# Output tiles of a Mamba block: the gate one group behind the products, gated tiles turned in pairs in another PSUM bank

## What was changed

The gate of an output tile ("tail", now VectorE's alone) is put at the earliest in the group after the one in which the product ended. TensorE's turn is a unit of its own: once a step, in group 2, up to two gated tiles are turned into the two halves of one bank (MC in the steps up to 109, MU after), VectorE's additions follow, and the stores stand one group later. In the steps up to 109 a product begins only in group 3; in later ones there are six units a step in place of eight, and a slab of weights may be used 2 groups after its load in place of 3. In the steps after 109 three things move: the matmul that makes delta (and ScalarE's evacuation of it) goes behind the turn of du, the z projection goes behind the product with B of the next group, and SyncE's loads of group 3 go to the end of the step.

```diff
+def turn_bank(s):
+    return MC if s <= NSTEP - LEAD else MU          # NSTEP - LEAD is 109
...
-            return i in slab_at and self.G - slab_at[i] >= 3
+            return i in slab_at and self.G - slab_at[i] >= (2 if key[0] == "out" else 3)
...
         def post():
-            what = posts.pop(0)
-            put(*what)
-            if what[0] == "tail":
-                posts.append(("add",) + what[1:])
+            if posts and posts[0][0] < self.G:
+                what = posts.pop(0)[1]
+                put("tail", *what)
+                turns.append((self.G, what))
+        def turn_back():
+            bk = turn_bank(self.s)
+            here = [w for G, w in turns if G < self.G][:2]
+            del turns[:len(here)]
+            for h_, (c, dm, n, _) in enumerate(here):
+                put("turn", c, dm, n, bk, h_, len(here))
+                put("add", c, dm, n, bk, h_, len(here))
+                stores.append((c, dm, n))
...
-                while posts and state["bk"] == bk:
-                    post()
...
-            if part in (1, 2) and posts:
-                post()
...
-                while self.G - g0 < 4:
+                while self.G - g0 < 3:
...
+                    while self.s <= NSTEP - LEAD and self.g != 3:
+                        yield None
                     for part in range(4):
                         out_part(c, dm, part)
                         yield 3
-                    if self.s <= NSTEP - LEAD:
-                        yield None
-                        yield None
...
         def background(g):
+            if g == 2:
+                turn_back()
+            if g == 3:
+                while stores:
+                    put("store", *stores.pop(0))
+            post()
...
-            if state["unit"] == 3:
-                if s > NSTEP - LEAD or g % 2:
-                    state["unit"] = next(unit_it)
-            elif posts:
-                post()
+            if state["unit"] == 3 and (g % 2 if s > NSTEP - LEAD else g == 0):
+                state["unit"] = next(unit_it)
...
-            def turn_out(n, bk):
-                take(pe, bk, ("outT", n))
+            def turn_out(n, bk, h_=0, of=1):
+                if h_ == 0:
+                    take(pe, bk, ("outT", n))
+                else:
+                    turn["outT", n] = turn["outT", n - 1]
                 for q in range(4):
-                    tr = pe.transpose(out=bank(bk).bitcast(BF16)[:, q * P:(q + 1) * P],
+                    o = h_ * TC + q * P
+                    tr = pe.transpose(out=bank(bk).bitcast(BF16)[:, o:o + P],
                                       in_=ring(pst, n, 3)[:, q * P:(q + 1) * P], identity=ident[:])
-                tr.then_inc(full[bk], 1)
+                if h_ == of - 1:
+                    tr.then_inc(full[bk], 1)
...
-                if s + 2 < NSTEP:
+                late = s > NSTEP - LEAD
+                if s + 2 < NSTEP and not late:
                     delta_in(s + 2)
                 if more:
                     turn_du(s + 1, None)
                 times_b(G0 + 2)
                 total(s, "1")
                 units(s, 1)
+                if s + 2 < NSTEP and late:
+                    delta_in(s + 2)
...
-                if more:
+                if more and s <= NSTEP - LEAD:
                     project("z", s + 1, MU)
...
                 times_b(G0 + 4)
+                if more and s > NSTEP - LEAD:
+                    project("z", s + 1, MU)
                 units(s, 3)
...
                 sweep(s, "3")
-                units(s, 3)
+                if s <= NSTEP - LEAD:
+                    units(s, 3)
...
+                if s > NSTEP - LEAD:
+                    units(s, 3)
+                    if s + 1 < NSTEP:
+                        load_slab("z", s + 1)
```

More of the change, by code:

```diff
@@ L148, in _fill @@
         slab_at, slab_fin, qo_at, big_at, half_at = {}, set(), {}, {}, {}
-        drip, later, casts, act_evacs, silu_evacs, posts = [], [], [], [], [], []
+        drip, later, casts, act_evacs, silu_evacs, posts, turns, stores = ([] for _ in range(8))
         q_fin = set()
@@ L189, in post @@
         def post():
-            what = posts.pop(0)
-            put(*what)
-            if what[0] == "tail":
-                posts.append(("add",) + what[1:])
+            if posts and posts[0][0] < self.G:
[10 more added lines that the diff above has]
+                stores.append((c, dm, n))
         def out_part(c, dm, part):
             if part == 0:
-                bk = (MB, MC)[dm % 2] if self.s > NSTEP - LEAD else MB
-                while posts and state["bk"] == bk:
-                    post()
-                state["bk"] = bk
+                state["bk"] = (MB, MC)[dm % 2] if self.s > NSTEP - LEAD else MB
                 n = self.out_no[c, dm] = len(self.out_no)
@@ L204, in out_part @@
             put("out", c, dm, part, bk)
-            if part in (1, 2) and posts:
-                post()
             if part == 3:
                 slab_fin.add(SPOS["out", c, dm])
-                posts.append(("tail", c, dm, n, bk))
+                posts.append((self.G, (c, dm, n, bk)))
         def units():
@@ L394, in _fill @@
                 q_fill("fill")
-        assert not posts and not act_evacs and state["unit"] == "end"
+        assert not posts and not turns and not act_evacs and state["unit"] == "end"
 def build_program():
@@ L859, in units @@
                             mm.then_inc(full[bk], 1)
-                    elif what == "tail":
-                        c, dm, n, bk = v
-                        turn_out(n, bk)
+                    elif what == "turn":
+                        c, dm, n, bk, h_, of = v
+                        taken_out(pe, "out", c, dm)
+                        turn_out(n, bk, h_, of)
                     elif what == "half":
@@ L1245, in scalar_program @@
                     put_dbc(jd)
+                if s + 2 < NSTEP and late:
+                    delta_exp(s + 2)
                 if s + 2 < NSTEP:
@@ L1357, in cap, with out_add @@
                                   op0=ALU.min).then_inc(capped, 1)
-            def out_add(n, bk):
+            def out_add(n, bk, h_=0, of=1):
                 complete(dve, "outT", n)
@@ L1364, in out_add @@
                     dve.wait_ge(ld_x[n - 3 * NKD], x_turn(n - 3 * NKD) + 32)
-                dve.tensor_add(out=out_x(n), in0=bank(bk).bitcast(BF16)[:, 0:TC], in1=out_x(n)) \
-                    .then_inc(free[bk], 1)
+                op = dve.tensor_add(out=out_x(n),
+                                    in0=bank(bk).bitcast(BF16)[:, h_ * TC:(h_ + 1) * TC],
+                                    in1=out_x(n))
+                if h_ == of - 1:
+                    op.then_inc(free[bk], 1)
             def units(s, g):
@@ L1380, in units @@
                     elif what == "add":
-                        c, dm, n, bk = v
-                        out_add(n, bk)
+                        c, dm, n, bk, h_, of = v
+                        out_add(n, bk, h_, of)
             def total(s, slot):
@@ L1759, in load_half, with store_out @@
                              .rearrange("p k f -> p (k f)")).then_inc(ld_half[m % 4], 16)
-            def store_out(c, dm, n, bk):
+            def store_out(c, dm, n):
                 taken_out(sp, "outT", n)
@@ L1821, in units @@
                                      in_=x_view(c, dm)).then_inc(ld_gx[n % 3], 16)
-                    elif what == "add":
+                    elif what == "store":
                         store_out(*v)
@@ L1954, in sync_program @@
                     store_dg(j + 1, 2, 0)
-                if s + 1 < NSTEP:
+                if s + 1 < NSTEP and s <= NSTEP - LEAD:
                     load_slab("z", s + 1)
@@ L1979, in sync_program @@
                 if dm >= 1:
-                    store_out(0, dm - 1, 3 * NKD + dm - 1, None)
-            store_out(0, NKD - 1, 4 * NKD - 1, None)
+                    store_out(0, dm - 1, 3 * NKD + dm - 1)
+            store_out(0, NKD - 1, 4 * NKD - 1)
             for k in range(3):
```

## The computation

```python
xn  = _layernorm(x)                         # x: 8 x 2048 x 1024
fwd = _mamba(xn, ...)                       # scan over 2048 tokens, 2048 channels, 16 states
bwd = flip(_mamba(flip(xn), ...))
s   = concatenate([fwd, bwd], axis=-1) @ wproj.T + bproj
g   = _silu(_L0_ffn_ref(xn, W1, b1, W2, b2))    # ternary weights, 1024 -> 4096 -> 1024
return x + s * g
# in _mamba:
delta = softplus(dt @ wdt.T + bdt)
h = exp(delta_t * A) * h + (delta_t * u_t) * B_t     # every token
y = (h @ C_t + u * Dp) * silu(z);  return y @ wout.T
```

## Where the time went without the edit

| | |
|---|---|
| median of the runs | 3097.75 us |
| profiled execution, its own time | 3086.78 us |
| its span, slowest core | 3085.2 us (cores: 3047.8 to 3085.2) |
| VectorE busy | 2816.6 us, 91% |
| ScalarE busy | 2522.7 us, 82% |
| TensorE busy | 2473.1 us, 80% |
| GpSimd busy | 2365.6 us, 77% |
| the chain that ended last | TensorE 39%, ScalarE 24%, issue 12%, VectorE 9% |

### One profiled run, no edit

How to read it: one execution, slowest core, us unless ns; L and a number is a source line. 1 busy time by engine, 2 the same in 40 slices (tenths; PEclk the granted TensorE clock), 3 DMA queues, 4 the chain that set the end, 5 groups by cost and what they waited for, 6 DMA issues and landing times.

```text
span 3085.2 us, 55175 instructions; the slowest of 8 cores (3047.8 to 3085.2 us)
## 1 busy us (share of the span) xinstructions
PE 2473.1 (80%) x14504; PEld 1188.9 (39%) x14504; DVE 2816.6 (91%) x2037; ACT 2522.7 (82%) x4343; POOL 2365.6 (77%) x1746
## 2 busy tenths in 40 slices
PE   5466887888876778788888888888888887888986
PEld 2233333433433333344434433444444343443443
DVE  4689998899889999999999999999999998999886
ACT  3579998999989999888978898889888876666562
POOL 2369886887768888788888877888888876777663
PEclk9788998999987888899999999999999998998788
DMA  9659878776675645722243223432252433745334
GB/s 196 168 124 212 188 161 178 153 166 169 186 163 144 163 136 143 189 86 94 89 131 103 87 91 88 134 101 89 88 136 90 134 104 96 209 128 162 109 120 133
DMA packets 358989, 419.73 MB, mean 136 GB/s; under 512 B 104992, under 2 KB 279456, under 8 KB 347168
## 3 DMA queue, kind: packets, MB, share of 16 engines
q1 hardware_dynamic: 334944, 380.90, 42.6%
q0 software_dynamic: 22736, 34.90, 7.9%
q10 hardware_dynamic: 1008, 0.40, 0.1%
HBM read 381.49 MB, written 77.91 MB: 149 GB/s over the span
## 4 chain that ended last, share of the span: by engine, by line
PE 39%; ACT 24%; issue 12%; DVE 9%; SPq 5%; POOL 5%; DMA 4%; ACTq 1%; DVEq 0%; POOLq 0%
PE ps L681 9%; PE ps L804 7%; ACT ps L1110 6%; DVE hb L1332 6%; PE ps L856 6%; ACT hb L1110 4%; PE ps L830 4%; PE ps L841 3%; POOL hb L1557 3%; PE ps L766 3%; PE ps L711 2%; DVE hb L1343 2%; ACT L1110 2%; POOL hb L1533 2%; DMA wp_scr<-ev 1%
## 5 line engine op out<-in xcount | busy, mean ns | idle before, releaser
L1557 POOL TENSOR_TENSOR hb<-hb,Csl 128x1024 bf16<-128x1024 bf16 x512 | 1086.5, 2122 | 459.1 <-DVE hb L1343 440.1
L1332 DVE TENSOR_TENSOR_SCAN hb<-hb,ps 128x1024 bf16<-128x1024 bf16 x512 | 1159.0, 2264 | 79.6 <-PE ps L774 57.5
L1332 DVE TENSOR_TENSOR_SCAN hb<-ps,hb 128x1024 bf16<-128x1024 f32 x512 | 1168.8, 2283 | 31.7 <-ACT ps L1110 29.7
L1533 POOL TENSOR_TENSOR hb<-du,Bsl 128x1024 bf16<-128x1024 bf16 x512 | 1087.6, 2124 | 65.3 <-PE ps L804 55.7
L1110 ACT ACTIVATE hb<-delta,A_sb 128x512 bf16<-128x512 bf16 x1024 | 681.0, 715 | 166.3 <-PE ps L804 164.3
L804 PE MATMUL ps<-hb,ident 128*128 128x512 bf16 x2048 | 566.8, 402 | 180.3 <-POOL hb L1557 176.2
L1110 ACT ACTIVATE ps<-delta,A_sb 128x512 f32<-128x512 bf16 x1024 | 659.7, 676 | 37.4 <-DVE hb L1332 37.1
L681 PE MATMUL ps<-xn,win 128*128 128x512 bf16 x1920 | 501.4, 409 | 40.9 <-ACT duT L1047 34.6
L766 PE MATMUL ps<-Bsl,duT 128*128 128x128 bf16 x4096 | 335.9, 229 | 129.8 <-DVE hb L1332 112.0
L1343 DVE TENSOR_TENSOR hb<-hb,Csl 128x1024 bf16<-128x1024 bf16 x512 | 354.1, 692 | 35.7 <-ACT hcar L1118 34.5
L804 PEld LDWEIGHTS ps<-hb,ident 128*128 128x128 bf16 x2048 | 194.0, 101 | 459.6 <-issue 290.0
(11 more groups left out here) (108 smaller groups left out, 2533.5 us busy)
## 6 DMA issues: line engine op xcount, KB each, us to landing
win<-winq SPq DMA_DIRECT2D x208, 256.0 KB, 2.7
arena<-w1t_sl SPq DMA_DIRECT2D x64, 512.0 KB, 7.0
slab<-w1q SPq DMA_DIRECT2D x32, 1024.0 KB, 5.6
arena<-w2t_sl SPq DMA_DIRECT2D x64, 512.0 KB, 5.3
slab<-w2q SPq DMA_DIRECT2D x32, 1024.0 KB, 5.6
slab<-wp_scr SPq DMA_DIRECT2D x24, 1024.0 KB, 5.2
Csl<-bc_scr SPq DMA_DIRECT2D x32, 512.0 KB, 7.8
y_scr<-yb SPq DMA_DIRECT2D x128, 128.0 KB, 1.8
```

Of the source, the lines that this page charges most:

```text
L1332: dve.tensor_tensor_scan(out=h, data0=d0, data1=d1, initial=0.0, op0=ALU.mult, op1=ALU.add).then_inc(scanned, 1)
L1533: pool.tensor_mul(out=hb_half(G, 1).rearrange("p (n t) -> p n t", n=2), in0=ring(du, s, 2).unsqueeze(1).broadcast_to([P, 2, TC]), in1=bcas ...
L1557: pool.tensor_mul(out=hb_half(G, 0), in0=hb_half(G, 0), in1=ring5(Csl, q)[:, 0:1024]).then_inc(pc_done, 1)
```

## Expected

VectorE was taken to set the pace. Of its 44 us idle, 25 to 30 come back, with some 5 in the last steps: 30 to 35 us off a median of 3098, about 3064 us, range 3030 to 3092.

## Timing with the edit

The edit saved 0.88% of the run time.

The changed kernel took 3051.79 us (median of 12 runs, 3042.34 to 3188.12) against 3087.84 us before (12 runs, 3069.47 to 3229.29). The ratio is 0.9912, with a 95% interval of 0.9887 to 0.9938, about 27 us. The profiled execution has a span of 3049.8 us on its slowest core, core 2 (cores: 3015.1 to 3049.8). VectorE (2815.7 us), ScalarE (2524.3) and GpSimd (2370.3) are as busy as before. TensorE shows 2401.7 us where it showed 2473.1, but 260 of its 14504 matmuls are missing from this record, so the two are not compared.

A forecast was written before the change was run, and what follows sets the result against it.

The forecast's parts named there:

- 44 us of idle VectorE: Among the output tiles, 2495 to 2947 us: VectorE's idle time, of which 25 to 30 us were to come back.
- the two waits from which it drew the gain: Among the output tiles: TensorE idle 24.7 us for the gated tile and 25.2 us for ScalarE to empty delta's bank.
- VectorE sets the pace: Ahead of the output tiles: VectorE busy for 243 of 245 us, 20.9 us a step, so it bounds the kernel.
- 24 gates and 24 additions: Among the output tiles: VectorE's new work of 0.727 and 0.666 us each, 33 us, all kept by the change.
- The 5 us more in the last steps: Last steps, where du and delta are reordered too: some 5 us gained beyond the 25 to 30.
- TensorE's wait for the gated tile: Among the output tiles: 24.7 us of idle TensorE, removed by the gate a group behind and the turn's own bank.
- putting delta behind the turn of du: Late steps: takes away TensorE's 25.2 us of waiting for ScalarE to empty the bank that holds delta.
- The clock: TensorE's granted clock, 0.86 among the output tiles against 0.97 ahead, may rise a little if the gaps close.
- the products would pile up at the end: Last steps: thinner products pile up, VectorE waits for ScalarE in a shared bank; 2 us on 18 steps, 3110 us.

## Review

### Why the prediction was right, and where it was not

**The main cause.** TensorE no longer stands still in front of work that the next scan needs, once for VectorE's gate and once for VectorE's addition. 17.5 of the 27 us were made in three of the 128 steps, 107 to 109, which fell from 84.2 to 66.7 us. There TensorE stood twice a step: 3.1 us in group 0 for the gated tile, which it had to turn back, and 2.7 us in group 1 for the addition, which alone freed the PSUM bank of the next product. Behind that stood two of a product's four units, 16 matmuls that took 6.1 us, most of it at half the full clock, and then the u projection, so that VectorE waited 17.4 us in the three steps. With the addition moved ahead, so that only the wait for the bank was gone, they took 76.1 us. With both waits gone and the product's units where they had been, 72.2. With only the units moved out of group 1, which left the wait for the gate in group 2 and took most of the wait for the bank away, 67.8; with all of it 66.7.

**Which half of the change made the gain** is seen only over a longer stretch. From step 105 to 125 the whole change gains 25 us (508.1 to 483.3). With the product's units left in their old places it gains 23 (484.8), with the new places alone 3 (505.0). So it was the gate in a later group, the turn in another bank and the new order of delta, z and the loads in the steps after 109 that carried it (the last of these gains 6 by itself), and the new places for the most part moved time from one step to another. From step 126 on the kernel with the old places took 3.7 us more, so in all they are worth some 5 of 26 us. That kernel also holds other work in some later steps, so the 5 us can't be given to one edit.

**The time.** 3064 us was forecast, 3030 to 3092, and 3051.8 us measured; 30 to 35 us less were forecast and about 27 measured (ratio 0.9912, 0.9887 to 0.9938). Part of this is luck. The forecast started from 3098 us, the median of three runs, 10 us above the median of all twelve. Its 44 us of idle VectorE were those of the worst core, where a usual one had 38. And of the two waits from which it drew the gain one gave little and the dearest was not among them, so that errors of either sign stand in a sum that came out near.

**That VectorE sets the pace, that its 24 gates and 24 additions stay, and that only its idle time can be won back** held: they took 33 us before and 33 us after (17.5 and 15.6), and VectorE's idle time among the tiles fell from 44 to 14 us. Two different cores stand behind these two numbers, and the one before was the worst in the late steps. On the median core it fell from 38 to 14 us over steps 105 to 125, 24 us where 25 to 30 were forecast.

**The 5 us more in the last steps,** where delta and du are reordered too, came in nearly: steps 124 and 125 fell from 49.9 to 45.9 us, and the work from step 126 on from 85.4 to 84.7.

**That TensorE's wait for the gated tile is what the turn's new place removes** held, and its price depended on its place. Put back into the changed kernel in group 2, where two of the product's units no longer stand behind it, 7.5 us of it in three steps cost 2.9 us (69.6 against 66.7), about the time that VectorE itself then waits for the turn. What it cost in the late steps, where it was 19.1 us long, no run shows by itself.

**The step that failed: that putting delta behind the turn of du takes 25.2 us of TensorE's waits away and that much of the gain follows from it.** The waits went, the gain hardly came. With this order alone in the kernel before, 28.8 us of such waits closed in 16 late steps, but TensorE's wait for the gate grew from 19.1 to 27.0 us, and the steps fell by 6 us, from 380.3 to 374.2. With delta alone put first again in the changed kernel 31.6 us of such waits came back and cost 4 us in these steps and 2 behind them. These late steps had just 20 us of idle VectorE on a usual core, so there was little to win.

**The wait that the prediction left out.** It named the wait for the gate and the wait for ScalarE, and not that of the product for VectorE's addition in the same bank, only 8.2 us in three waits in the trace. For its length it was the dearest of those that were removed or put back alone: 8.1 us of standing, 8.1 us of time in the three steps (5.7 if the 2.4 us are taken off that the same edit cost in the two steps ahead of them). In a list by totals it stood below both of them, and an average of 24.8 us a step over the whole stretch hid that on a usual core three steps took 28 and the others 21 to 26.

**The clock** was forecast to rise a little. Over steps 105 to 125 it went from 0.90 to 0.94 on the median core, in the three steps from 0.82 to 1.00, and TensorE's busy time there fell from 66.1 to 56.1 us for the same matmuls. The Trainium skill, page "TensorE: Matmul & The Clock Gate", section "A second HAM failure mode: psum-queue depth-cycling", tells of a kernel whose TensorE idles briefly between groups of matmuls and so swings between the two clock levels, with 379 ns for a matmul of 512 columns at the full one. This case agrees: 379 ns a matmul after the change, 470 ns on the mean before it.

**That the products would pile up at the end,** with TensorE or VectorE waiting for ScalarE in the shared bank (3110 us), did not happen: the last two pairs of steps ahead of 126 took 48.3 and 45.9 us against 48.7 and 49.9. Its sum leaves out a step: 2 us on each of 18 steps are 36 us more, and 3110 is reached only if some 24 us of the gain stay.

**A wait that nobody forecast** came with the change: in steps 110 to 113 a product waits on six of the eight cores for the load of y, 1.4 to 5.8 us. The two cores without it took 89.3 us for these steps, the three with over 4 us of it 94.7 to 95.6. On the slowest of them VectorE stands for 4.5 us in one piece right behind it. So in this execution it took up to 6 us on single cores, and the metric goes by the slowest.

**What stays open.** About 2 of the 27 us can't be given to any of the steps 105 to 125. The late steps differ between the cores of one execution (380 to 384 us on six cores before, 396 and 398 on the two with the lowest clock), so that their 4 to 7 us are less sure than the 17.5. How much of the 17.5 is the slow clock and how much the standing itself is known only in part: the 8.1 us for the bank are standing, as the clock hardly moved with them (0.82 to 0.84, TensorE's busy time 66.1 to 65.3 us), and for the other 9.4 no run kept the clock while it kept the wait for the gate in group 0. All step times are of one profiled execution for each kernel.

### What to carry to other kernels

Price a wait by what stands behind it in that engine's program, not by its length: 8 us of TensorE waiting for a bank ahead of two units of a product cost 8 us, while 7.5 us of it waiting for the gate in a group with slack cost 3, and 29 us of waits that VectorE had mostly hidden gave 6 back. Cut a stretch into its steps before taking an average: here three steps of 19 held 17 of the 38 us of idle VectorE and gave most of the gain. Then add the steps up again: an edit that took 16 us out of these three gave 13 of them back in the next four. When TensorE's product is gated by VectorE, turned by TensorE and freed by VectorE again, each in program order, put a group between product and gate, another between gate and turn, and give the turn a bank that the next product doesn't need.

### What the runs showed of the hardware

TensorE ran the same 16 matmuls of 128x512 in 6.05 us (378 ns apart on the mean, most of them at the 1.2 GHz level) behind waits of 3.13 and 2.69 us, and in 3.61 us (226 ns apart, at the 2.4 GHz level) where it had stood for 0.93 us just ahead of them. The granted clock was 1.00 up to 2545.9 us and 0.50 from 2546.0 to 2556.1: it fell just behind the wait of 3.13 us, which ended at 2545.07, and the wait of 2.69 us came when it was low already. With the addition moved ahead, so that only the first wait was left, the clock of the three steps was 0.84, against 0.82 with both. In the changed kernel with the product's units in their old places the clock was 0.50 from 2531 to 2537 us, behind a wait of 2.71 us for GpSimd, and 16 matmuls took 6.07 us. So beside the 17.5 us of standing in the three steps there were 10 us of slower matmuls (66.1 against 56.1 us of busy time), which stand in no list of waits.

Cores of one execution, with the same program and the same amount of work, took 380 to 384 us on six cores and 396 and 398 us on two for steps 110 to 125 of the kernel before, with a granted clock of 0.91 on core 2 and 0.85 on core 5. The page of this profile shows the slowest core, core 5, and its rows alone overstate what a usual core has to gain: VectorE was idle for 55 us on it from step 105 to 125, and for 38 us on the median core.
